# Three stores of image 1 moved ahead of the two halves of image 6's load

## The diff under test

In SyncE's list, the entries (S, 1, 0, 2) and (S, 1, 2, 4), which store pieces 0 to 3 of image 1, stand ahead of (LA, 6, 0), the load of the first half of image 6; (S, 1, 4, 6) stands between the two halves of that load. Everything else is as it was.

```diff
                                (L, 4, 0), (L, 4, 1), (L, 5, 0), (L, 5, 1), (S, 0, 0, 2), (S, 0, 2, 4),
-                               (S, 0, 4, 6), (S, 0, 6, 8), (LA, 6, 0), (LA, 6, 1), (S, 1, 0, 2), (S, 1, 2, 4),
-                               (S, 1, 4, 6), (S, 1, 6, 8), (LA, 7, 0), (LA, 7, 1), (S, 2, 0, 2), (S, 2, 2, 4),
+                               (S, 0, 4, 6), (S, 0, 6, 8), (S, 1, 0, 2), (S, 1, 2, 4), (LA, 6, 0), (S, 1, 4, 6),
+                               (LA, 6, 1), (S, 1, 6, 8), (LA, 7, 0), (LA, 7, 1), (S, 2, 0, 2), (S, 2, 2, 4),
```

## What the kernel has to compute

```python
x = x + _L0_conv_ref(_gn(x), W1, W2)     # x: (64, 256, 56, 56) float32, _gn: group norm, 32 groups

def _L0_conv_ref(x, W1, W2):
    b, c, h, w = x.shape
    y = jnp.mean(x, axis=1).reshape(b, h * w)
    y = jax.nn.relu(jnp.einsum('bi,oi->bo', y, W1))       # 3136 -> 196
    y = jax.nn.sigmoid(jnp.einsum('bh,oh->bo', y, W2))    # 196 -> 3136
    idx = jnp.argsort(jnp.abs(y), axis=1)[:, :REMOVED_NUM]   # the smaller half
    y = y.at[rows, idx].set(0.0)
    y = y.reshape(b, 1, SPATIAL, SPATIAL)
    return jnp.broadcast_to(y, (b, PLANES, SPATIAL, SPATIAL))
```

## The kernel as it stood

| | us |
|---|---|
| time, median of 3 runs | 190.56 (190.45 to 191.05) |
| span of the profiled execution, slowest core (4) | 191.4 |
| spans of the eight cores | 186.0 to 191.4 |
| PE busy | 144.4 (75%) |
| DVE busy | 109.4 (57%) |
| ACT busy | 74.1 (39%) |
| POOL busy | 59.6 (31%) |
| DMA, main queue | 88.1% of 16 engines, 56.3 MB |
| SyncE's longest wait for a store to land | 13.3 |

### Profiler output for the unedited kernel

The page is one execution under the profiler, slowest core; times in us unless marked ns, Lnnn a source line. Parts: engine busy times, 40 slices in busy tenths (PEclk is TensorE's granted clock), DMA queues, the critical chain, the costliest instruction groups (busy, mean ns, idle before and its releaser), DMA issues.

```text
span 191.4 us, 3337 instructions; the slowest of 8 cores (186.0 to 191.4 us)
## 1 busy us (share of the span) xinstructions
PE 144.4 (75%) x1271; PEld 62.9 (33%) x1271; DVE 109.4 (57%) x284; ACT 74.1 (39%) x173; POOL 59.6 (31%) x60
## 2 busy tenths in 40 slices
PE   0049999998969699999999999999999731147200
PEld 0013454642323422554624452344463110011000
DVE  0049496003657559911546685995686877889400
ACT  2001112013858466846864673697002540013200
POOL 6000010103000436002302025862203989729910
PEclk9999999999999858888679698886978965555555
DMA  5999999999999999997999999999911688089997
GB/s 135 250 303 321 334 353 312 348 301 351 328 326 328 330 321 329 397 367 177 268 327 378 196 323 273 389 356 346 350 67 72 265 338 337 0 341 377 362 349 250
DMA packets 13432, 56.80 MB, mean 297 GB/s; under 512 B 1108, under 2 KB 2644, under 8 KB 13284
## 3 DMA queue, kind: packets, MB, share of 16 engines
q1 hardware_dynamic: 13128, 56.30, 88.1%
q10 hardware_dynamic: 288, 0.29, 0.6%
HBM read 30.90 MB, written 25.69 MB: 296 GB/s over the span
## 4 chain that ended last, share of the span: by engine, by line
PE 46%; DMA 15%; SPq 14%; DVE 10%; POOL 5%; issue 3%; ACT 2%; POOLq 1%; ACTq 0%
DMA xs<-x 15%; SPq L249 11%; PE net_bank L488 9%; PE sums_ps L332 9%; PE spread_ps L474 6%; PE net_bank L408 6%; PE stat_bank L381 5%; PE net_bank L440 5%; DVE marks L774 4%; POOL xs L700 4%; DVE xs L737 2%; SPq L279 2%; PE count_bank L448 2%; DVE count_consts L784 1%; DVE count_consts L779 1%
## 5 line engine op out<-in xcount | busy, mean ns | idle before, releaser
L488 PE MATMUL net_bank<-count_consts 128*128 128x512 f16 x145 | 42.9, 424 | 12.7 <-DMA count_consts<-count_table 12.1
L700 POOL TENSOR_TENSOR xs<-xs,gate_copy 128x784 f32<-128x784 f32 x22 | 40.4, 1850 | 31.8 <-ACT gate_copy L635 31.8
L737 DVE TENSOR_TENSOR xs<-xs,spread_ps 128x784 f32<-128x784 f32 x42 | 38.5, 967 | 10.0 <-PE spread_ps L474 9.8
L574 ACT ACTIVATE marks<-xs,small 128x1568 uint8<-128x1568 f32 x24 | 38.5, 1603 | 0.5
L774 DVE TENSOR_SCALAR_CACHE_REDUCE marks<-gates,count_consts 128x392 uint8<-128x392 f32 x40 | 24.8, 621 | 21.3 <-ACT gates L616 20.0
L332 PE MATMUL sums_ps<-xs,consts 128*32 128x392 f32 x256 | 30.3, 564 | 1.4 <-DMA xs<-x 1.3
L474 PE MATMUL spread_ps<-masks,count_consts 128*128 128x392 bf16 x64 | 21.8, 414 | 6.3 <-DVE masks L810 3.1
L488 PEld LDWEIGHTS net_bank<-count_consts 128*128 128x128 f16 x145 | 13.6, 109 | 29.4 <-DMA count_consts<-count_table 12.1
L748 DVE BATCH_NORM_STATS2 masks<-xs 128x6 f32<-128x392 f32 x32 | 15.2, 552 | 12.0 <-DMA count_consts<-count_table 12.0
L635 ACT COPY gate_copy<-spread_ps 128x392 f32<-128x392 f32 x22 | 10.4, 486 | 28.2 <-PE spread_ps L474 26.0
L779 DVE SCALAR_TENSOR_TENSOR count_consts<-count_bank,count_consts 128x16 int32<-128x16 f32 x40 | 7.0, 174 | 20.6 <-PE count_bank L448 20.5
(11 more groups left out here) (62 smaller groups left out, 110.3 us busy)
## 6 DMA issues: line engine op xcount, KB each, us to landing
xs<-x SPq DMA_DIRECT2D x32, 784.0 KB, 24.3
out<-xs SPq DMA_DIRECT2D x18, 784.0 KB, 12.4
out<-xs SPq DMA_DIRECT2D x5, 1568.0 KB, 6.2
w_sb<-w SPq DMA_DIRECT2D x1, 2352.0 KB, 27.6
out<-xs SPq DMA_DIRECT2D x5, 392.0 KB, 3.4
w_sb<-w SPq DMA_DIRECT2D x2, 784.0 KB, 29.1
out<-xs SPq DMA_DIRECT2D x1, 1176.0 KB, 6.0
w_sb<-w_rest SPq DMA_DIRECT2D x2, 392.0 KB, 29.9
```

What stands on the lines that cost most here:

```text
L488: t.matmul(bank[:, :], before, before.unsqueeze(1).to_broadcast([P, 4, P]), start=True, stop=True)
L574: sc.activation(unread, xs[:, n % SLOTS, t2, h * CUT:(h + 1) * CUT], ACT.Square, bias=minus_shift[n % 2], accum_out=squares[n % 2][:, j:j ...
L700: nc.gpsimd.tensor_tensor(values, values, gate, ALU.add).then_inc(pool_added, 1)
L737: v.tensor_tensor(values, values, gate, ALU.add).then_inc(added, 1)
```

## A guess before measuring

The prediction took TensorE's matmuls in program order as the chain, with image 6's reserve nearly used up by the stores: 190.56 us plus a likeliest slip of 0.2 us gave 190.8 us, between 189.9 and 192.5 us.

## Timing with the edit

Slower: a run takes 4.0% more time than it did.

| | before | after |
|---|---|---|
| time, median of 4 runs (us) | 190.76 (190.45 to 191.05) | 197.95 (197.63 to 198.91) |
| ratio | | 1.040, 95% interval 1.032 to 1.049 |
| span of the profiled execution, slowest core (us) | 191.4 (core 4) | 195.8 (core 6) |
| PE busy (us) | 144.4 | 143.0 |
| chain: share of DMA | 15% | 31% |

The kernel is 7.2 us slower, and no engine has more work. In the runs where both are listed, the time is 1.8 us above the slowest core's span. By that measure the profiled execution before, at 191.4 us, was one of about 193.2 us (an estimate), slower than the timed ones; the spans of the two profiles therefore differ by only 4.4 us. Medians are of all runs, ratios and their intervals of those in the chip's faster state alone, so that a ratio can differ a little from the quotient of two medians.

A forecast was written before the change was run, and what follows sets the result against it.

The forecast's parts named there:

- what counts: Chain of waits: runs through TensorE's matmuls in program order; a load matters only if landing after its reading matmul is due.
- SyncE's wait: SyncE waits for a store of image 0 until 86.1 us; the two stores issue inside it, at about 79 to 81 us.
- the earlier load of image 7: Image 7's load is issued earlier than 107.8 us, but no wait for it stands on the chain: worth nothing.
- the gap as credit: DMA engines at 86 to 88 us: the stores fill a gap worth about 2.5 us, taken off 5.2 us of queue.
- the prediction's own reserve of 3.9 us: TensorE's read of image 6's second quarter: landing at about 99.5 us still just in time, reserve nearly used up.
- the due time: TensorE's reads of image 6: first half at 99.6 and 100.7 us, second half from 106.75 us.
- no price behind the wait: Clearly slower case: loads and stores share engines worse, both halves of image 6 come 2 us late, 192.5 us; slower 0.35.
- a pause of TensorE: Way to faster: a short pause answered with a higher granted clock, or emptier queue behind 110 us: 189.6 us; faster 0.18.
- The third store: Ahead of image 6's second half: that half lands 4.5 to 5.5 us later, about 104 and 106 us, read from 106.75 us.

## Review

### Why the prediction was wrong

**Main cause.** Two stores of image 1, 1.6 MB, went into the one DMA queue ahead of image 6's first half. That half landed 6.9 us later (its second quarter at 102.4 us instead of 95.5, mean of the cores) and TensorE, due to read it at about 97 us, waited 5.4 us. The kernel went from 190.8 to 198.0 us. On another chip, where the kernel before took 191.3 us, it took 191.4 us with the third store alone moved, 197.3 us with the first two alone ahead, and 190.3 us with the order kept but the first three stores of image 1 cut to a sixteenth of their bytes.

**Right in the main: what counts.** The prediction said that TensorE's matmuls in order carry the chain here, and that the load matters only if it lands after the matmul that reads it is due. So it was for TensorE: the third store alone made the second half late, but not too late, and cost nothing. It left out ScalarE, whose ordered list waits for the same image (below). It also said rightly that the stores would be issued inside SyncE's wait; they were issued by 77.6 us, before the 79 to 81 us it gave. It said that the earlier load of image 7 brings nothing: this load was issued at 97.6 us instead of 107.8 (slowest cores), landed only 1 us earlier, and no run shows a gain.

**Wrong: the gap as credit. This is the step that failed.** The prediction took two stores as 5.2 us of queue and gave back 2.5 us for a gap that they would fill; that made a landing 2.7 us later. Measured were 6.9 us. The gap was read from GB/s. Its row gives 157 GB/s from 86 to 88 us, beside 367 before; that alone would be 1.1 us. The 2.5 us come out only for the whole slice of 4.8 us at 177 GB/s (4.8 x (1 - 177/367)). From 86 to 88 us the engines were 59% busy, which leaves 0.8 us; but from 88 to 92 us they were 88% and 94% busy at 182 and 245 GB/s: the transfers were slow, the engines hardly free. Over 84 to 96 us the eight cores moved a mean of 254 GB/s before and 267 after, which is 0.16 MB more in 12 us; at 267 GB/s that is 0.6 us of credit. Each store ahead cost 3.1 us (landings at 95.5, 98.7 and 101.7 us with none, one and two), above the 2.6 us of the prediction; two further profiles with two stores ahead had 101.7 and 102.3 us, so some 0.6 us are scatter. With 6.9 us in place of 2.7, the prediction's own reserve of 3.9 us already gives a slip of 3.0 us and 193.6 us, above its range. The Trainium skill, "DMA: Bandwidth & Descriptors", section "Two DMAs through the same engine are not ordered", says that within one queue of one DMA engine descriptors start in order; the trace agrees, with 3.1 us of landing for each store put ahead.

**Wrong: the due time.** The prediction took 99.6 and 100.7 us, from the slowest core of the execution before. The same reads began at 95.2 to 99.3 us and 96.1 to 100.3 us on the other cores. That execution was untypical, too: its mean granted clock from 84 to 96 us was 0.84 over the cores, against 0.91 to 0.95 in six of the seven other profiles, and in the two of those where TensorE hardly waited (third store alone moved; first three stores small) the second read began at about 97 us in the mean. So 3.9 us of reserve were in truth about 1.5 us (97 less 95.5). One core can't stand for eight: even in the execution before, the reserve at the second read went from none on one core to 6.9 us on another.

**Wrong: no price behind the wait.** The range ended at 192.5 us, with a 2 us wait counted one for one. In the kernel after, the mean wait was 5.4 us and the loss 7.2 us. From 100 to 108 us the granted clock was 0.58 and 0.56 on the slowest core, that is 1.2 GHz and not 2.4 for most of the stretch, after TensorE had been busy for 0.84 us out of four. Over the eight cores it was 0.64 there, and 0.91 in the kernel before. With the first two stores ahead, dummy matmuls in the wait brought it from 0.69 to 0.92, and the time fell from 197.3 to 195.8 us, with overlapping intervals. That this is a part of the loss is likely and not shown, as the kernel with the small stores had 0.80 and lost nothing. The prediction named a pause of TensorE as a way to be faster, by a higher clock; the runs showed a lower clock behind the pause. The Trainium skill, "TensorE: Matmul & The Clock Gate", section "Loop structure matters more than you think", sketches a loop with a long wait for a DMA before every matmul and says that its matmuls run cold. The trace agrees behind the second wait, where eight matmuls took 1.53 or 1.54 us on every core; behind the first they took about 1.5 us on four cores and still 0.87 us on the other four. Lateness is also passed on by ScalarE's ordered list: where TensorE's reads were moved later, its wait fell to 1.3 us in the mean, ScalarE still stood for 4.9 us before image 6's sums (0.8 us in the kernel before), and the kernel took 196.6 us. How the loss divides between TensorE's wait, this path and the clock was not separated.

**The third store.** The prediction had the three stores together put the second half 4.5 to 5.5 us later, still without a wait. It came 9.5 us later (110.0 us instead of 100.5), without a wait at the read only because that read had slipped, too. The third store costs nothing alone (191.4 us) and 0.6 to 1.2 us beside the other two, which is within the intervals.

### What to carry to other kernels

Before a store is put ahead of a load in one queue, charge it in full to the landing of the load, and take credit only for time in which the busy share of the DMA engines is low; low GB/s at a high share is slow transfer, not room. Compare landing and read on every core, and in more than one execution, not on the slowest core of one. Where the reserve is used up on all cores, a wait can cost more than its length: here 5.4 us of waiting came with a loss of 7.2 us. A mean of 1.5 us, most of it on a few cores that were ahead, came with none.

### What the runs showed of the hardware that was not expected

With loads and stores of 0.8 MB mixed in the queue, a landing moved by about 3.1 us for each such transfer put ahead, with the 16 engines near 100% busy; core 6 moved 210 to 213 GB/s from 88 to 92 us and 402 GB/s from 76 to 80 us, at nearly the same busy share (1.04 and 0.99). Why the busy engines moved half the bytes was not tried.

With one store ahead the mean wait was 1.2 us and the kernel took 1.3 us more than before; with two it was 4.1 us and 6.0, with all three moved 5.4 us and 7.2. By the mean span of the cores one and two stores cost 2.4 and 6.2 us. The loss is larger than the wait; that it grows faster, these runs don't show.
